# Last feed-forward of a two-layer perceiver block: 14 of 16 token tiles computed by their two experts' rows instead of by all eight experts

**Profiler page.** One profiled execution on the slowest core, in us unless ns is written; L12 is line 12 of the kernel. 1 busy time (PEld: TensorE's weight loads), 2 busy tenths in 40 slices (PEclk: granted clock), 3 DMA queues, 4 the chain that ended last, 5 costly groups with the idle time before them and its releaser, 6 DMA issues. The chain is left out here.

```text
span 2830.6 us, 56219 instructions
## 1 busy us (share of the span) xinstructions
PE 2679.6 (95%) x17068; PEld 2019.8 (71%) x17068; DVE 1337.2 (47%) x4654; ACT 1301.0 (46%) x5195; POOL 674.3 (24%) x868
## 2 busy tenths in 40 slices
PE   6999999989999899977899999998799999998999
PEld 5888888867444344434687777777688888877887
DVE  3555555446677544434554444444233333343333
ACT  2555555433666566644655555664222222222333
POOL 1332333156455400031333333310500000000000
PEclk9999999989999999988999999999899999998999
DMA  5222222100500034322544433322600000001000
GB/s 178 70 68 68 61 71 76 36 19 1 186 16 1 10 115 134 99 57 55 145 114 110 114 96 112 105 86 105 152 0 0 0 0 0 0 0 34 8 7 11
DMA packets 158166, 178.25 MB, mean 63 GB/s; under 512 B 31884, under 2 KB 125513, under 8 KB 157411
## 3 DMA queue, kind: packets, MB, share of 16 engines
q1 hardware_dynamic: 131970, 148.26, 17.6%
q0 software_dynamic: 13824, 25.23, 4.0%
q10 hardware_dynamic: 12256, 3.44, 0.8%
HBM read 141.12 MB, written 48.28 MB: 67 GB/s over the span
## 5 line engine op out<-in xcount | busy, mean ns | idle before, releaser
L221 PE MATMUL rt_kn_key_ps<-moe_w_wk,all_big 128*128 128x512 f32 x560 | 255.8, 609 | 8.2 <-remote 5.3
L2226 PE MATMUL sa_work_ps<-sa_xnT,all_big 128*128 128x128 f32 x2048 | 237.4, 279 | 17.5 <-POOL all_big L2486 7.4
L2226 PEld LDWEIGHTS sa_work_ps<-sa_xnT,all_big 128*128 128x128 f32 x2048 | 234.1, 195 | 19.8 <-issue 12.0
L708 ACT ACTIVATE xa_probsT<-xa_probsT_ps 128x256 f32<-128x256 f32 x512 | 191.0, 374 | 99.5 <-PE xa_probsT_ps L573 94.1
L553 PE MATMUL xa_misc_ps<-xa_xnT,cross_folded 128*128 128x256 f32 x1024 | 233.3, 382 | 0.7 <-ACT xa_xnT L674 0.7
L596 PE MATMUL xa_misc_ps<-cross_folded,xa_mixT 128*128 128x256 f32 x1024 | 229.3, 379 | 0.0
L553 PEld LDWEIGHTS xa_misc_ps<-xa_xnT,cross_folded 128*128 128x128 f32 x1024 | 196.4, 192 | 31.7 <-ACT xa_misc_ps L683 3.3
L596 PEld LDWEIGHTS xa_misc_ps<-cross_folded,xa_mixT 128*128 128x128 f32 x1024 | 194.6, 190 | 26.5
L2323 ACT ACTIVATE sa_kT<-sa_work_ps,sa_bias_k 128x128 f32<-128x128 f32 x256 | 73.0, 368 | 291.6 <-PE sa_work_ps L2226 291.6
L573 PE MATMUL xa_probsT_ps<-all_ident,xa_probs 128*128 128x128 f32 x1024 | 197.3, 274 | 4.7 <-DVE xa_probs L834 3.8
L221 PEld LDWEIGHTS rt_kn_key_ps<-moe_w_wk,all_big 128*128 128x128 f32 x560 | 105.6, 195 | 133.0 <-issue 111.8
(11 more groups left out here) (333 smaller groups left out, 5165.0 us busy)
## 6 DMA issues: line engine op xcount, KB each, us to landing
all_big<-rk SPq DMA_DIRECT2D x256, 128.5 KB
xa_pair<-pairs SPq DMA_DIRECT2D x64, 256.5 KB, 14.9
pairs<-all_big SPq DMA_DIRECT2D x64, 128.5 KB, 2.8
moe_w_wk<-in_ctx_dram SPq DMA_DIRECT2D x64, 128.0 KB, 2.4
pairs<-xa_keys SPq DMA_DIRECT2D x64, 128.0 KB, 1.9
cross_folded<-in_L_ffn_w_gate_dram SPq DMA_DIRECT2D x32, 192.0 KB, 2.4
cross_folded<-in_L_ffn_w_up_dram SPq DMA_DIRECT2D x32, 192.0 KB, 2.7
xa_last_key<-in_ctx_dram SPq DMA_DIRECT2D x64, 64.0 KB, 3.0
```

Of the source, the lines that this page charges most:

```text
L221: pe.matmul(self.key_ps[m % self.banks][0:n, :], self.ctxT[:, c * P:c * P + n], self.wk[:, q * 512:(q + 1) * 512], start=True, stop=True). ...
L708: act.activation(probsT[:, b % 2, :, r * P:(r + 1) * P], probsT_ps[s % 2][:, 0:KB * P].rearrange("p (k n) -> p k n", k=KB), ACT.Copy).then ...
L2226: ins = pe.matmul(ps[:, j, :], w[:, c, h * HD:(h + 1) * HD], xnT[:, c, :], start=(c == 0), stop=(c == NC - 1))
```

**Starting point.**

| | before |
|---|---|
| median of 3 runs (lowest to highest) | 2825.55 us (2822.3 to 2827.35) |
| profiled execution, its own time / span | 2832.33 / 2830.6 us |
| TensorE (PE) busy | 2679.6 us, 95% |
| VectorE (DVE), ScalarE (ACT), GpSimd (POOL) busy | 47%, 46%, 24% |
| mean granted TensorE clock | 0.973 |
| storing a finished pair of tiles, issue to landing | 2.1 us |

**Task.**

```python
def _L1_ffn_ref(hidden_states, gate_w, fc1_w, fc1_b, fc2_w, fc2_b, alpha):
    x = hidden_states.reshape(-1, H)                       # 2048 tokens, H = 256
    probs = jax.nn.softmax(x @ gate_w, axis=-1)            # 8 experts
    gate_score, gate_idx = jax.lax.top_k(probs, 2)
    gate_score = gate_score / jnp.sum(gate_score, axis=-1, keepdims=True)
    onehot = jax.nn.one_hot(gate_idx, 8, dtype=x.dtype)
    combine = jnp.einsum('tk,tke->te', gate_score, onehot) * alpha[None, :]
    h = jnp.einsum('th,ehi->eti', x, fc1_w) + fc1_b[:, None, :]
    h = jax.nn.gelu(h, approximate=False)                  # 256 hidden features
    y = jnp.einsum('eti,eih->eth', h, fc2_w) + fc2_b[:, None, :]
    return jnp.einsum('eth,te->th', y, combine).reshape(B, S, H)
...
x = x + _L1_attn_ref(_layernorm(x), ...)
x = x + _L1_ffn_ref(_layernorm(x), ...)
```

**Modification.** In the self attention's loop, from the second iteration on, each tile that the attention has finished is normalized, routed and given two places: an expert has a stretch of rows in DRAM, and a token's place in it is the number of earlier tokens with that expert, counted by a matmul with a triangle of ones. Two indirect DMAs write the tile's normalized rows there. After 14 tiles VectorE works out a list of 35 blocks of 128 rows, each with its expert and first row (14 x 2 full blocks and at most 7 more for stretches that end inside a block). The feed-forward then computes the 35 blocks: rows are read by a register's address, turned, multiplied with weights that a register addresses, turned again, put through gelu, multiplied back, and stored over the rows read. The two last tiles are computed by all experts as before, and beside it 28 indirect DMAs gather the two results of each token of the 14 tiles, which VectorE weighs and adds. Both weight matrices and a copy of the bias on all partitions are loaded during the self attention.

```diff
+TOP = 2
+DENSE = 2
+RT = NT - DENSE
+ROOM = RT * P
+TILES = TOP * RT + E1 - 1
+EXPERT_ROWS = E1 * ROOM + (E1 - 1) * P
+ROWS_AHEAD = 6
 ...
 # self attention, SyncE
+            sp.wait_ge(listed, 1)
+            sp.wait_ge(scattered, RT * 16 * TOP)
+            for j in range(ROWS_AHEAD):
+                start = sp.value_load(q["tiles"][0:1, 1, j:j + 1], min_val=0, max_val=EXPERT_ROWS - P)
+                sp.dma_start(q["rows"][:, j, :], expert_rows[bass.ds(start, P), :]).then_inc(rows_ahead, 16)
 # self attention, TensorE
+            def turn_routed(n):
+                pe.wait_ge(r_normed, n + 1)
+                for c in range(NC):
+                    ins = pe.transpose(turn_ps[:, D + c * P:D + (c + 1) * P], r_xn[:, c * P:(c + 1) * P], ident[:, :])
+                ins.then_inc(r_turned, 1)
+            def choose_experts(n):
+                pe.wait_ge(r_xnT_ready, n + 1)
+                for c in range(NC):
+                    ins = pe.matmul(logits, r_xnT[:, c, :], w["gate_w"][:, c, :], start=(c == 0), stop=(c == NC - 1))
+                ins.then_inc(r_routed, 1)
+            def count(n):
+                pe.wait_ge(r_chosen, n + 1)
+                pe.wait_ge(r_placed, n)
+                pe.matmul(count_ps, upto[:, :], chosen[:, :], start=True, stop=False)
+                pe.matmul(count_ps, ones[:, :], before[:, :], start=False, stop=True).then_inc(r_counted, 1)
 ...
-            with pe.Fori(0, NT - 1) as i:
-                project_qk(i + 1, False)
+            def iteration(i, route):
+                project_qk(i + 1, False, route)       # turn_routed before the last heads, choose_experts behind them
                 mix(i, False)
                 project_v(i + 1, False)
+                if route:
+                    count(i - 1)
                 turn_x(i + 2)
                 project_out(i)
                 score(i + 1)
+            iteration(0, False)
+            with pe.Fori(1, NT - 1) as i:
+                iteration(i, True)
+            pe.wait_ge(r_placed, RT)
+            pe.matmul(total_ps, ones[:, :], before[:, :], start=True, stop=True).then_inc(totalled, 1)
             mix(NT - 1, True)
             project_out(NT - 1)
 # self attention, VectorE, one iteration
                 shift(i, link)
+                if route:
+                    stats_routed(i - 1, link)
                 keep_q(i + 1, 1)
                 divide(i, link)
+                if route:
+                    normalize_routed(i - 1)
 ...
                 stats_of(i + 2, link)
+                if route:
+                    shift_routed(i - 1)
                 for g in range(NG):
                     keep_mix(i, g)
                 normalize(i + 2)
+                if route:
+                    choose(i - 1, link)
+                    place(i - 1, link)
                 add(i, link)
 ...
+            list_tiles(link)
 # self attention, GpSimd, one iteration
+                scale_routed(i - 1)
                 scale_of(i + 2)
+                scatter(i - 1)                        # two indirect DMAs of 128 rows
 # feed-forward, SyncE
+            def load(j):
+                sp.wait_ge(rows_turned, j - ROWS_AHEAD + 1)
+                start = sp.value_load(tiles[0:1, 1, j:j + 1], min_val=0, max_val=EXPERT_ROWS - P)
+                sp.dma_start(rows[:, j % ROWS_AHEAD, :], expert_rows[bass.ds(start, P), :]).then_inc(rows_loaded[j % ROWS_AHEAD], 16)
+            def store(j):
+                start = sp.value_load(tiles[0:1, 1, j:j + 1], min_val=0, max_val=EXPERT_ROWS - P)
+                sp.wait_ge(out_kept, j + 1)
+                sp.dma_start(expert_rows[bass.ds(start, P), :], kept[:, j % KEPT, :]).then_inc(kept_stored[j % KEPT], 16)
 # feed-forward, TensorE
+            def first(j):
+                owners[j] = pe.value_load(tiles[0:1, 0, j:j + 1], min_val=0, max_val=E1 - 1)
+                pe.wait_ge(rowsT_ready, j + 1)
 ...
+                for c in range(NC):
+                    ins = pe.matmul(mid_ps[j % 2][:, 0, :], rowsT[:, j % 2, c, :],
+                                    fc1[:, bass.ds(owners[j], 1), c, :].rearrange("p a f -> p (a f)"), start=(c == 0), stop=(c == NC - 1))
+                ins.then_inc(mid_made, 1)
+            def turn_mid(j):
+                pe.wait_ge(mid_kept, j + 1)
 ...
+                for f in range(FC):
+                    ins = pe.transpose(hidden_ps[:, f * P:(f + 1) * P], mid[:, j % 2, f * P:(f + 1) * P], ident[:, :])
+                ins.then_inc(mid_turned, 1)
+            def second(j):
+                pe.wait_ge(hidden_ready, j + 1)
 ...
+                for f in range(FC):
+                    ins = pe.matmul(out_ps[j % 2][:, 0, :], hidden[:, j % 2, f, 0:P],
+                                    fc2[:, bass.ds(owners[j], 1), f, :].rearrange("p a d -> p (a d)"), start=(f == 0), stop=(f == FC - 1))
+                ins.then_inc(out_made, 1)
 ...
+            for j in range(TILES):
+                first(j)
+                if j + 1 < TILES:
+                    turn_rows(j + 1)                  # two transposes
 ...
+                if j > 1:
+                    second(j - 2)
+                turn_mid(j)
+            second(TILES - 2)
+            dense_first(0)
+            second(TILES - 1)
+            for e in range(E1):
+                if e + 1 < E1:
+                    dense_first(e + 1)
+                if e == 0:
+                    bias()
+                dense_second(e)
 # feed-forward, ScalarE
+            def gelu(j):
+                owner = act.value_load(tiles[0:1, 0, j:j + 1], min_val=0, max_val=E1 - 1)
+                act.wait_ge(mid_turned, j + 1)
 ...
+            for j in range(TILES):
+                if j + 1 < TILES:
+                    keep_rows(j + 1)                  # PSUM to SBUF, 128 x 256
 ...
+                gelu(j)
 # feed-forward, VectorE
+            def keep_out(j):
+                owner = dve.value_load(tiles[0:1, 0, j:j + 1], min_val=0, max_val=E1 - 1)
+                dve.wait_ge(out_made, j + 1)
+                if j >= KEPT:                         # KEPT = 3
+                    dve.wait_ge(kept_stored[j % KEPT], 16 * (j // KEPT))
+                dve.tensor_tensor(kept[:, j % KEPT, :], out_ps[j % 2][:, 0, :],
+                                  every_b[:, bass.ds(owner, 1), :].rearrange("p a d -> p (a d)"), ALU.add).then_inc(out_kept, 1)
+            for j in range(TILES):
+                keep_mid(j)                           # PSUM to SBUF, 128 x 256
 ...
+                if j > 1:
+                    keep_out(j - 2)
 ...
+            for e in range(E1):
+                add(e)
+                for t in COMBINE.get(e, ()):
+                    combine(t)                        # 10 of the 14 tiles here
+            for t in range(EARLY, RT):
+                combine(t)
 # feed-forward, GpSimd
+            for n in range(KEPT):
+                pool.wait_ge(kept_stored[n], 16 * ((TILES - 1 - n) // KEPT + 1))
 ...
+            for t in range(RT):
+                for k in range(TOP):
+                    pool.indirect_dma_start(out=got[:, t, k, :], out_offset=None, in_=expert_rows,
+                                            in_offset=bass.IndirectOffsetOnAxis(ap=q["slots"][:, t, k:k + 1], axis=0),
+                                            bounds_check=EXPERT_ROWS - 1, oob_is_err=False).then_inc(gathered[t], 16)
```

More of the change, by code:

```diff
@@ L2198, in _ @@
                 weights.load_scales(sp, m, scales_loaded[m % SCALE_SLOTS])
-            with nc.allow_non_contiguous_dma(reason="small rows, one bias per partition"):
-                for to, what in ahead:
+            for to, what in ahead[:2]:
+                sp.dma_start(to, what).then_inc(gate_loaded, 16)
+            with nc.allow_non_contiguous_dma(reason="one bias per partition"):
+                for to, what in ahead[2:]:
                     sp.dma_start(to, what).then_inc(ahead_loaded, 16)
-            sp.wait_ge(ahead_loaded, 16 * len(ahead))
+            sp.wait_ge(ahead_loaded, 16 * len(ahead[2:]))
+            sp.wait_ge(listed, 1)
[3 more added lines that the diff above has]
+                sp.dma_start(q["rows"][:, j, :], expert_rows[bass.ds(start, P), :]).then_inc(rows_ahead, 16)
+            sp.wait_ge(rows_ahead, 16 * ROWS_AHEAD)
         @block.tensor
@@ L2290, in _ @@
                 score(i + 1)
[L2291 to L2303, removed]
+            iteration(0, False)
+            pe.wait_ge(gate_loaded, 32)
+            pe.wait_ge(r_consts_ready, 1)
+            with pe.Fori(1, NT - 1) as i:
+                iteration(i, True)
+            pe.wait_ge(r_placed, RT)
+            pe.matmul(total_ps, ones[:, :], before[:, :], start=True, stop=True).then_inc(totalled, 1)
             mix(NT - 1, True)
             project_out(NT - 1)
[L2306 to L2309, removed]
         @block.scalar
@@ L2346, in _, with keep_routed, exp_routed, iteration @@
             keep_xnT(1)
-            with act.Fori(0, NT - 1) as i:
+            def keep_routed(n):
```

(217 more changed lines are left out.)

354 lines of the change are left out of this document (185 added, 169 removed).

**Estimate beforehand.** The prediction took TensorE as the limit where the change acts. Its terms, -218 - 11 - 4 + 89 + 18 + 4 + 6 + 18 = -98 us, gave about 2728 us; it expected 2730 us, between 2700 and 2785.

**Effect.** The edit saved 3.4% of the run time.

The changed kernel takes 2727.04 us (median of 8 runs, 2724.9 to 2734.87) where the kernel before took 2824.84 us beside it: a ratio of 0.9659, with a 95% interval of 0.9648 to 0.9669, or 97.8 us less. The granted clock's mean is 0.973 in both.

The account below looks back on a forecast made before the run.

Parts of the forecast that it names:

- TensorE's work in the last feed-forward: Last feed-forward: 7/8 of the 512 matmuls removed, 218 us, and 7/8 of the transposes and routing matmuls, 11 us.
- Routing in the attention: 14 of 15 attention iterations: two transposes and four narrow matmuls add 1.3 us each, 18 us; hand-offs 4 us.
- VectorE's new chain: Attention loop: the added VectorE work falls into a 12.65 us wait and should cost little; 4 us allowed for hand-offs.
- Blocks: Feed-forward: 35 blocks of four matmuls and four transposes, 2.53 us each, 89 us; register reads 0.5 us per block, 18 us.
- the price of 0.48 us a matmul: Last feed-forward: one matmul with 256 moving columns, two records, costs 0.48 us on TensorE.
- The end: After the last block's store: 28 gathers at 1.02 us, 28.6 us, run beside the pair's 31 us; 6 us added.
- the 233 us that the forecast took away: Last feed-forward: 218 us of matmuls, 11 us of transposes and routing matmuls, 4 us of waiting for the second weights.
- the 31 us that it left to the pair: Feed-forward's end: the remaining pair of tiles takes 31 us, with the gathers running beside it.
- The strongest way to the other side: Blocks: TensorE idles, clock falls to 1.2 GHz, 5.1 us a block before waits; about 2835 us; slower got 0.03.

**Why the prediction was right, and where it wasn't.**

The forecast was 2730 us and the time 2727.04 us, and the main cause is the one forecast: TensorE's work in the last feed-forward. Computing 14 of 16 tiles by two experts instead of eight left 204 of 516 matmuls with 256 columns (two records each), 111.3 us instead of 249.0 us on TensorE, for 27.6 us of new transposes. The feed-forward fell from 260.2 to 155.2 us, the attention that now routes the tiles grew by 7.4 us, and the sum, -97.6 us, is what the runs show (-97.8 us). That the 35 blocks of 128 rows stand on the path one behind the other is shown by taking seven away: with 28 blocks the feed-forward lost 17.4 us, 7 times the 2.49 us from one block to the next.

That the total came within 3 us of the forecast is luck. Several terms were mis-sized by 9 to 21 us, and their errors cancel:

- *Routing in the attention: 22 us were forecast* (1.3 us of TensorE work in each of 14 iterations and 4 us of hand-offs). Measured: 7.4 us between the two kernels; with all routing taken out of the attention the stage was 9.4 us shorter. An iteration grew by 0.6 us only. The price was busy time over count of small groups of matmuls. Part of the added work fell into gaps: in 60 us of the loop TensorE was busy 59.0 us before and 59.7 us after. That the narrow matmuls also overlap their neighbours would account for the rest, but no run shows it apart. That VectorE's new chain would fit into its 12.65 us wait for TensorE held; 4.71 us of it are left.
- *Blocks: 107 us were forecast* (2.53 us of TensorE work each, and 0.5 us for reading registers and hand-offs). Measured: 97.7 us. With constant expert numbers and rows a block took 2.16 us, so four matmuls and four transposes cost less than 2.53 us; the price of 0.48 us a matmul, from busy time over count, was too high: in the chain of work that ended last, four of the pair's matmuls take 1.73 us. Reading the expert's number and the first row into registers, on four engines and not five, added 0.33 us a block, 11.5 us in all, where 0.5 us had been allowed without a row to price it. The remaining 10 us are single events: the first two blocks took 3.4 us each, at a low granted clock (below); three blocks beside the routing of the pair took 3.2, 3.7 and 4.5 us, the last two behind table loads on ScalarE and VectorE's chain for the pair's weights; the chain took 1.0 us to start, and 3.2 us more than a block to end.
- *The end: 37 us were forecast behind the blocks* (31 us for the last pair, whose tiles all experts compute, 28.6 us of gathers hidden beside it, and 6 us). Measured: 57.5 us. This is the step that failed. First, GpSimd starts an indirect gather every 1.30 us; the forecast took 1.02 us, the time that one is busy. So 28 of them take 36.7 us, and they start 3.4 us after the last block; with the pair left out, gathers, combining and storing alone took 45.1 us. Second, the pair did not run undisturbed beside them: TensorE's semaphore updates came up to 20 us late, ScalarE and VectorE waited 54 us in all for them, partly at the same time, and the pair ended behind the last gather. With direct DMAs in place of the indirect ones the end took 36.6 us, as forecast, whether SyncE or GpSimd issued them. As an estimate from these times, about 8 us of the 20.5 us go to the pace (45.1 against 37 us) and 12 us to the late updates (57.5 against 45.1 us). Why an indirect gather makes the updates late stays open.
- The pace stood in the trace of the kernel before. Of the 104 indirect DMAs whose mean busy time was the price, 57 waited for nothing but their own issue, 18.3 us in all or 0.32 us each:

```profile
L1018 POOL DMA_INDIRECT all_big<-slot_out,xa_places x104: 992/999/1138, 1330.0 to 1803.3; - x104
  issue: 18.3, 57
```

- Added up against the forecast, the attention came out 14.6 us and the blocks 9.3 us cheaper, and the end 20.5 us dearer; the 233 us that the forecast took away and the 31 us that it left to the pair were together 3.8 us more than the 260.2 us of the old stage.

The strongest way to the other side, that idle time drops TensorE to 1.2 GHz (half of the full clock) during the blocks, did not come about beyond the first two blocks: the granted clock was 0.57 in the stretch from 2575 to 2582 us, after TensorE had waited 6.5 us and 4.7 us at the attention's end, and 1.00 from 2582 to 2680 us:

```profile
2575.00:2582.00 7.00, 6.57 (x19) 3.99 (x18) 1.86 (x6) 3.31 (x7) 0.13 (x1) 0.57 0.06 19
2582.00:2600.00 18.00, 17.50 (x91) 13.87 (x91) 6.59 (x16) 7.68 (x22) 0.83 (x2) 1.00 0.28 89
```

These are two stretches of the changed kernel: busy us of TensorE, its weight loads, VectorE, ScalarE and GpSimd, then the granted clock, the DMA share and GB/s. The clock fell again in the end, where TensorE waited 4.1 us and 12.2 us because the gelus that it needs came late: it was 0.76 from 2695 to 2702 us and 0.67 from 2713 to 2720 us, and a group of eight matmul records took 2.91 us there instead of 1.99 us.

**What to carry to other kernels.**

Skipping work by routing paid here because the dense stage was bound by TensorE and the blocks that replace it overlap so far that TensorE works nearly all the time; addressing by a register cost some tenths of a microsecond a block (0.33 us of 2.49), not the saving. Price the way back, the gathers, as a chain of its own: it starts only after the last store, and the pace of an indirect gather is its start-to-start time (1.30 us), not its busy time (1.02 us). Work placed beside indirect gathers should be checked in the trace for waits that no instruction explains; a total that comes out as forecast can hide errors of over 20 us in both directions.

**What the runs showed of the hardware that was not expected.**

- TensorE's semaphore updates can be late beside indirect gathers issued by GpSimd: from about the seventh of 28 on, updates to ScalarE came 3, 7 and 20 us after the work's recorded end, until the gathers were over. Direct DMAs of the same engine on the same queue, with the same 1344 packets and 3.67 MB, had none, in one run; they read consecutive rows and were over in 15.2 us. What holds the updates back was not settled.
- 28 direct DMAs of 128 KB took GpSimd 15.2 us to issue, 0.54 us each, against 1.30 us for an indirect one.
- A register load from SBUF took 0.30 us on TensorE's sequencer, 0.27 us on SyncE, 0.32 us on ScalarE and 0.51 us on VectorE (medians of 35), and 0.15 to 0.19 us of register arithmetic followed. TensorE's row in the view of that line:

```profile
L2764 PEldq TENSOR_LOAD <-ff_tiles x35: 300/302/485, 2573.5 to 2664.7; - x35
```

The Trainium skill, "DMA: Bandwidth & Descriptors", section "Latency and other measured facts", gives a floor of about 600 ns for `tensor_load`, without saying from which memory. The trace does not agree for these loads from SBUF: the medians of all four engines are below it. What 35 blocks lose by register addressing, arithmetic included, is 11.5 us.
